# The gate's second half moved to the PSUM bank of the projections

## The edit

G1 of every step but the last goes to psf in place of psb. It then waits until ScalarE has copied the turned B columns out of psf (BT_done), where it waited for the Silu of G0. A0, which still goes to psb, waits for the Silu of G0, where it waited for the Silu of G1. The next two users of psf (the B and C columns' product in turn 11, the turned u in turn 12) get one wait more each, for the Silu of G1.

```diff
         def gate_bank(i, m):
-            return psy3(0) if i and is_last(m) else psb
+            return (psy3(0) if is_last(m) else psf) if i else psb
...
                     pe.wait_ge(BT_done, count(1, m, 0))
                     pe.wait_ge(xc_done, count(1, m, 1))
+                    pe.wait_ge(gate_done, count(2, m, -4))
                     for k in range(NJ):
                         last = mm((pst if is_early(m) else psf)[0:2 * S, 1, :], w_x_sb[:, k, DTR:DTR + 2 * S],
...
                     pe.wait_ge(u_done, count(1, m, 1))
+                    pe.wait_ge(gate_done, count(2, m, -2))
                     turn_u(0, m).then_inc(filled_dt, 1)
...
                 if s == 10:
                     if not is_last(m):
+                        pe.wait_ge(BT_done, count(1, (NC - 1, 1), 1) if is_late(m) else count(1, m, 3))
+                    project(gate_bank(1, m), w_ff_sb, nT, KM, [HID // 2 + 2 * P, HID // 2 + 3 * P]).then_inc(filled_back, 1)
+
+                    if not is_last(m):
                         pe.wait_ge(gate_done, count(2, m, 1))
-                    project(gate_bank(1, m), w_ff_sb, nT, KM, [HID // 2 + 2 * P, HID // 2 + 3 * P]).then_inc(filled_back, 1)
-
-                    if not is_last(m):
-                        pe.wait_ge(gate_done, count(2, m, 2))
                     project(up_bank(0, m), w_ff_sb, nT, KM, [0, P]).then_inc(filled_back, 1)
```

More of the change, by code:

```diff
@@ L1306, in back @@
                     if not is_last(m):
-                        pe.wait_ge(gate_done, count(2, m, 1))
+                        pe.wait_ge(BT_done, count(1, (NC - 1, 1), 1) if is_late(m) else count(1, m, 3))
                     project(gate_bank(1, m), w_ff_sb, nT, KM, [HID // 2 + 2 * P, HID // 2 + 3 * P]).then_inc(filled_back, 1)
                     if not is_last(m):
-                        pe.wait_ge(gate_done, count(2, m, 2))
+                        pe.wait_ge(gate_done, count(2, m, 1))
                     project(up_bank(0, m), w_ff_sb, nT, KM, [0, P]).then_inc(filled_back, 1)
```

## The computation

```python
x = x + mix                                   # mix: the Mamba block's output
og = x
h = _layernorm(x, ln2_w, ln2_b) @ ff_proj_w.T # 256 -> 1024
a, gate = jnp.split(h, 2, axis=-1)            # 512 and 512
h = _silu(gate) * a
return og + h @ ff_out_w.T                    # 512 -> 256
```

## Where the time went without the edit

| | before |
|---|---|
| median of 3 runs | 1322.62 us (1322.29 to 1326.65) |
| the profiled execution, its own time | 1323.98 us |
| span of its trace | 1322.3 us |
| TensorE matmul busy (PE) | 1230.5 us, 93% |
| VectorE busy (DVE) | 1007.8 us, 76% |
| ScalarE busy (ACT) | 1039.6 us, 79% |
| GpSimd busy (POOL) | 1079.4 us, 82% |
| chain that ended last, PE's share | 61% |
| the same, DVE's share and ACT's share | 15% and 4% |

### One profiled run, no edit

One profiled execution on the slowest core, in us unless ns is written; L12 is line 12 of the kernel. 1 busy time (PEld: TensorE's weight loads), 2 busy tenths in 40 slices (PEclk: granted clock), 3 DMA queues, 4 the chain that ended last, 5 costly groups with the idle time before them and its releaser, 6 DMA issues.

```text
span 1322.3 us, 24291 instructions
## 1 busy us (share of the span) xinstructions
PE 1230.5 (93%) x7678; PEld 1053.4 (80%) x7678; DVE 1007.8 (76%) x1800; ACT 1039.6 (79%) x2506; POOL 1079.4 (82%) x820
## 2 busy tenths in 40 slices
PE   5677899999999999999999999999999999999988
PEld 3466778887888888788888878888887888887876
DVE  2597969788796977879697797968779796878633
ACT  4989988798787879878797887879788787878521
POOL 2589898998988888888898988889898888889721
PEclk8799999999999999999999999999999999999998
DMA  2411112021121202112111211211111121202010
GB/s 67 177 49 41 49 41 78 21 81 49 33 81 49 78 20 82 48 35 81 51 57 41 75 39 50 81 45 61 41 57 57 50 73 47 66 32 75 17 49 16
DMA packets 29063, 74.02 MB, mean 56 GB/s; under 512 B 3080, under 2 KB 15744, under 8 KB 26496
## 3 DMA queue, kind: packets, MB, share of 16 engines
q1 hardware_dynamic: 28928, 72.35, 16.4%
HBM read 63.56 MB, written 4.58 MB: 52 GB/s over the span
## 4 chain that ended last, share of the span: by engine, by line
PE 61%; DVE 15%; issue 9%; ACT 4%; POOL 2%; DMA 1%; DVEq 0%; SPq 0%; POOLq 0%; ACTq 0%
PE psx L1241 10%; PE psy L1260 10%; PE pst L1123 8%; PE psb L1123 8%; DVE h L998 8%; PE psb L1117 6%; PE psf L1117 4%; PE psf L1209 2%; PE psf L1160 2%; PE psf L1149 2%; PE psb L1215 2%; DVE acc L971 2%; DVE sp_l L985 1%; DVE cbc L1073 1%; PE psx L1117 1%
## 5 line engine op out<-in xcount | busy, mean ns | idle before, releaser
L998 DVE TENSOR_TENSOR_SCAN h<-dA,state,psx 128x256 f32<-128x256 f32 x1024 | 682.6, 726 | 112.4 <-PE psx L1241 96.3
L577 POOL TENSOR_TENSOR hC<-h,bC 128x1024 f32<-128x1024 f32 x256 | 607.0, 2378 | 81.5 <-DVE h L998 74.8
L807 ACT ACTIVATE dA<-dt,neg_a 128x256 f32<-128x256 f32 x1024 | 434.2, 500 | 0.0
L1241 PE MATMUL psx<-ident,bxT 128*128 128x128 f32 x2048 | 306.0, 275 | 29.0 <-DVE h L998 23.8
L1241 PEld LDWEIGHTS psx<-ident,bxT 128*128 128x128 f32 x2048 | 243.9, 142 | 75.5 <-issue 29.3
L795 ACT ACTIVATE bxT<-uTs,BT 128x512 f32<-128x512 f32 x352 | 232.6, 715 | 67.2 <-PE psx L1241 65.7
L1260 PE MATMUL psy<-ident,hC 128*128 128x128 f32 x2048 | 265.5, 273 | 1.4 <-POOL hC L577 1.4
L1260 PEld LDWEIGHTS psy<-ident,hC 128*128 128x128 f32 x2048 | 233.1, 142 | 4.7 <-POOL hC L577 1.7
L561 POOL TENSOR_TENSOR bxT<-uTs,BT 128x1024 f32<-128x1024 f32 x80 | 152.1, 1902 | 24.8 <-PE psx L1241 24.8
L1117 PE MATMUL psb<-nT,w_ff_sb 128*128 128x256 f32 x496 | 121.8, 388 | 15.1 <-ACT yg L820 13.5
L1117 PEld LDWEIGHTS psb<-nT,w_ff_sb 128*128 128x128 f32 x496 | 89.3, 190 | 37.0 <-ACT yg L820 19.7
(11 more groups left out here) (168 smaller groups left out, 1641.4 us busy)
## 6 DMA issues: line engine op xcount, KB each, us to landing
bC<-bc_scratch SPq DMA_DIRECT2D x64, 512.0 KB, 3.9
cbc<-cw_scratch SPq DMA_DIRECT2D x15, 1024.0 KB, 4.7
xf<-in_x SPq DMA_DIRECT2D x16, 256.0 KB, 2.7
xk<-xn SPq DMA_DIRECT2D x16, 256.0 KB, 4.3
xb<-in_x SPq DMA_DIRECT2D x16, 256.0 KB, 4.3
out<-x SPq DMA_DIRECT2D x16, 256.0 KB, 2.2
w_in_sb<-in_w_in SPq DMA_DIRECT2D x1, 1024.0 KB, 5.4
w_ff_sb<-in_w_ff SPq DMA_DIRECT2D x1, 1024.0 KB, 5.8
```

The source lines that it names most:

```text
L577: nc.gpsimd.tensor_tensor(hC[:, s % RC], h[:, ring(s)], bC[:, g % RINGG, s % G:s % G + 1, :].to_broadcast([P, NJ, T]), ALU.mult).then_inc( ...
L807: last = nc.scalar.activation(dA[:, s % RA, j, :], dt[:, n[1], j, :], ACT.Exp, scale=neg_a[:, j, s:s + 1])
L998: last = nc.vector.tensor_tensor_scan(h[:, r, j, :], dA[:, s % RA, j, :], psx[bx_bank(fill)][:, k, :], state[:, b, j, s:s + 1], ALU.mult, ...
L1241: last = nc.tensor.transpose(psx[bx_bank(fill)][:, k, j * P:(j + 1) * P], bxT[:, ring(s), j, c:c + P], ident[:, :])
```

## Timing with the edit

The edit saved 1.4% of the run time.

| | before | after |
|---|---|---|
| median | 1324.21 us (4 runs, 1322.29 to 1326.65) | 1306.15 us (4 runs, 1303.14 to 1307.12) |
| the profiled execution, its own time | 1323.98 us | 1305.74 us |
| span of its trace | 1322.3 us | 1304.0 us |
| TensorE matmul busy (PE) | 1230.5 us, 93% | 1222.9 us, 94% |
| VectorE, ScalarE, GpSimd busy | 1007.8, 1039.6, 1079.4 us | 1006.0, 1037.6, 1077.8 us |

The ratio of the times is 0.9859, with a 95% interval of 0.9833 to 0.9885: the changed kernel is 1.4% faster, about 18 us. Nineteen more runs of the kernel before had a median of 1322.33 us, which makes it about 16 us.

What follows compares the result with a forecast made beforehand. The prediction took TensorE to bound the kernel where the change acts. From 1322.6 us it took 15 us for the removed wait and added 2 us for issue and longer waits: about 1309.6 us, predicted as 1310 us, range 1305 to 1317 us.

Steps and rivals of the forecast that it cites:

- The bound: TensorE bounds the kernel at the gate, idle 0.97 us after G1 until its Silu ends; the change removes that wait.
- G1 itself: At G1's start on TensorE: not held back, starting at 623.86 us after G0's Silu ended at 623.69 us.
- The two added waits: Before psf's next users, for G1's Silu: should hold nothing, may cost an estimated 0.1 us an iteration in issue time.
- The length of the wait: A0's wait on TensorE stands 16 times, 13.5 us in sum, up to 16 us with broken matmul overlap; 15 us taken.
- What is given back: Late in each iteration, at TensorE's scan waits: most gain survives; 2 us off for issue and longer waits.
- The sum: Whole kernel: 1322.6 - 15 + 2 = about 1309.6 us, predicted as 1310 us.
- The way to the other side: Each iteration's freed microsecond returns as longer waits, register waits cost TensorE 0.2 us more: near 1326 us; slower, chance 0.03.

## Review

### Why the prediction was right, and which term was too small

**The bound.** The prediction held that TensorE bounds the kernel around the gate and stands idle 0.97 us because the first a half A0 goes into the bank from which ScalarE still reads the gate's second half G1. That was right, and it is the main cause of the outcome: with G1 in the other bank but A0's wait for the Silu of G1 put back alone, the kernel took 1323.68 us, the time of the kernel before within 0.3% (1322.33 us beside it), against 1306.15 us without that wait. With one bank A0 starts up to 2.86 us after G1, with two it starts 1.73 us after it. The Trainium skill (PSUM — Partial Sum Buffer, PSUM bank collisions raise a hardware error) gives the rule to guard PSUM by bank and quadrant, not by address. No run here tests the difference: A0 fills the same 128x512 outputs as G1, so a guard by address would ask for the same wait.

**G1 itself.** The prediction held that G1 was not held back by the wait for the Silu of the first half G0. That is right in 14 of the 15 steps and wrong in the first, where TensorE stood idle ahead of G1 for 0.93 us until that Silu was over. The kernel did not gain by that one: with the wait put back alone it took 1304.96 us, and though TensorE then stood idle for 1.04 us ahead of G1 in the first step, its transposes of ygt, one group in each step, came next at 201.66 us, as they do without the wait.

**The two added waits.** They were to hold nothing and to cost an estimated 0.1 us an iteration in issue time. In the step at the middle of the trace they hold nothing, and a cost can't be seen either: the product behind the first of them starts 0.53 us after the group ahead of it both before (629.86 to 630.39 us) and after (622.28 to 622.81 us), and the turned u behind the second 0.43 us before (635.38 to 635.81 us) and 0.44 us after (627.80 to 628.24 us). In the first step the turned u waits 0.54 us after the change, but not for the Silu of G1, which ended at 165.91 us: ScalarE's copy of the B and C columns out of the same bank ended at 173.71 us, and the turned u starts at 173.81 us.

**The length of the wait.** This is the term that was too small. The prediction took 15 us for all steps, between the 13.5 us of the waits row and an upper 16 us; the starts in the traces give 17.7 us. The row of waits counts idle time alone. What a step loses is the distance from one product's start to the next one's, less the distance without a gap: up to 2.86 - 1.73 = 1.13 us, where the row says 0.97 us. Over the 15 waits of A0 this is 15.1 us. What the prediction left out is that behind the idle time A0's own eight matmuls took 0.10 to 0.11 us longer, 1.83 us from its start to the next group's in place of 1.72 us, 1.6 us in all. The last 1.09 us are G1's in the first step, which makes 17.7 us (the last digits rounded); the prediction had counted all 16 waits of the row as A0's.

**What is given back.** The prediction took 2 us off for issue and for some of the gain turning into longer waits. The size was about right, the place was not. It expected the longer waits late in each iteration, where TensorE waits for the scan. From the third step on nothing came back: 14.7 us of time for 14.5 us freed. There the reason that the prediction gave for most of the gain, that the scans start when TensorE has filled their inputs and so move up with it, covers all of it: VectorE's scans waited for TensorE 96.3 us in all before and 94.8 us after. But in the first two steps some 1.8 us of about 3 us came back, as a wait for the convolution (0.93 us), for the scan (1.21 us in place of 0.46 us) and for ScalarE's copy out of the bank of the projections (0.54 us). That these three were the ones is read from the timelines; no run changed them one by one.

**The sum.** 1310 us was forecast as the likeliest time and 1306.15 us measured, against a kernel before that took 1322.62 us in the runs the prediction had, 1324.21 us with one run more and 1322.33 us in 19 others. Of the 18.3 us between the two traces the change explains about 16 us, 17.7 freed less 1.8 given back; the prediction's 13 us (15 less 2) fell short by the size of the wait. The rest is chance in the granted clock: 1.8 us lie in the last 58 us, where it was 0.90 before and 0.97 after, and up to 0.7 us in the first two steps, where one product of the trace of before took 3.58 us in place of 1.89 us. The way to the other side, a freed microsecond given back in each iteration, happened in the first two steps only, and there in part.

### What to carry to other kernels

In this kernel two products that follow each other on TensorE, with ScalarE reading the first, cost one full read of the bank between them when they share it: 0.85 us with ScalarE ready when the first product ends, up to 1.13 us as it stood, and 0.1 us on top behind the idle time. Look for a bank whose tenant has just left and whose next tenant comes late, and move the first product there; the gain lies in the wait that then can be dropped, so check that it was dropped. Size it by start-to-start distances with and without the gap, not by the idle time that a wait row sums up. Look at the first steps by themselves: there the wait was another one, and there more than half of what was freed came back, while in the later steps all of it stayed.

### What the hardware showed besides

The granted clock goes with most of the spread between executions of one kernel. Of the 19 runs of the kernel before, the seven with a mean granted clock of 0.979 to 0.982 took 1323.72 to 1329.17 us, and the seven with 0.986 to 0.988 took 1317.91 to 1322.50 us. In the traces the low clock comes in stretches of some microseconds in the first 200 us and the last 140 us, at other places in each execution: from 200 to 1180 us the granted clock reads 1.00 in the traces of both before and after. A gain of 2 to 3 us drowns in that. With two of ScalarE's operations swapped in the kernel before, so that the Silu of G1 came first, A0 started 2.2 us sooner in all, and the median of 10 runs was 1322.00 us against 1322.33 us beside them. The distance between two equal groups in the middle of the trace shows such a gain better.

ScalarE's table load in front of the first Silu takes 1.28 us of each step. The Trainium skill (ScalarE: Activation LUTs, What ACT_TABLE_LOAD costs) measured about 1283 ns for the load; this trace agrees, with 1283 ns for each of 16.
